# A graph network's x2 stage: an edge weight split into size and sign instead of a product per row tile

**Trace summary.** How to read it: one execution, slowest core, us unless ns; L and a number is a source line. 1 busy time by engine, 2 the same in 40 slices (tenths; PEclk the granted TensorE clock), 3 DMA queues, 4 the chain that set the end, 5 groups by cost and what they waited for, 6 DMA issues and landing times.

```text
span 5869.4 us, 119386 instructions
## 1 busy us (share of the span) xinstructions
PE 4985.1 (85%) x30754; PEld 3923.1 (67%) x30754; DVE 3932.0 (67%) x15299; ACT 2762.6 (47%) x7059; POOL 3390.4 (58%) x3207
## 2 busy tenths in 40 slices
PE   0699999999588888879999999999977777566666
PEld 0467767776467777767777777777777777555555
DVE  1365666556389999985555555555557778788888
ACT  0355555555289999981111111111123333388887
POOL 0677777777555555543333333333257777677776
PEclk9999999999799999999999999999989999899999
DMA  9666666666356666654343433444357777666666
GB/s 324 174 145 141 146 144 143 144 146 144 64 172 193 193 190 193 192 186 123 117 119 116 120 117 118 119 117 120 109 177 247 241 242 249 203 186 188 187 188 177
DMA packets 608213, 970.66 MB, mean 165 GB/s; under 512 B 157339, under 2 KB 260885, under 8 KB 607295
## 3 DMA queue, kind: packets, MB, share of 16 engines
q1 hardware_dynamic: 461156, 711.08, 38.4%
q0 software_dynamic: 145792, 206.63, 17.2%
q10 hardware_dynamic: 1147, 51.78, 2.6%
HBM read 683.58 MB, written 336.72 MB: 174 GB/s over the span
## 4 chain that ended last, share of the span: by engine, by line
PE 54%; DVE 15%; issue 12%; POOL 8%; DMA 6%; SPq 3%; ACT 2%; DVEq 1%; POOLq 0%; ACTq 0%
PE bank L1863 12%; PE bank L1868 12%; POOL rows L772 8%; PE bank_pair L1765 5%; PE bank L1774 3%; PE bank L1772 3%; PE bank_pair L1953 3%; DMA rows<-z,wgidx 3%; PE bank L1803 3%; PE bank L1773 3%; PE bank_pair L1792 3%; SPq L516 2%; DVE nstats L963 2%; DVE nt L1321 2%; DVE stats L963 2%
## 5 line engine op out<-in xcount | busy, mean ns | idle before, releaser
L772 POOL DMA_INDIRECT rows<-x,wgidx x1176 | 1131.1, 962 | 631.5 <-ACT xn L1453 303.0
L772 POOL DMA_INDIRECT rows<-h,wgidx x588 | 555.4, 944 | 1077.8 <-DVE wgidx L1277 916.7
L1561 ACT ACTIVATE nhid<-bank,gb 128x512 f32<-128x512 f32 x392 | 269.4, 687 | 1381.9 <-PE bank L1868 1381.9
L1290 DVE TENSOR_SCALAR eq<-node_no,win_key 128x352 fp32r<-128x352 f32 (+2 forms) x2352 | 757.8, 378 | 22.4 <-PE bank_pair L1934 19.2
L1934 PE MATMUL bank_pair<-rows,eq 128*128 128x128 f32 x4704 | 592.8, 287 | 207.5 <-DMA rows<-z,wgidx 122.5
L772 POOL DMA_INDIRECT rows<-z,wgidx x588 | 609.9, 1037 | 239.2 <-issue 162.4
L1863 PE MATMUL bank<-gw,nhid 128*128 128x128 f32 x6272 | 736.2, 276 | 1.8 <-issue 1.8
L1934 PEld LDWEIGHTS bank_pair<-rows,eq 128*128 128x128 f32 x4704 | 565.8, 200 | 234.6 <-issue 234.3
L1863 PEld LDWEIGHTS bank<-gw,nhid 128*128 128x128 f32 x6272 | 716.0, 192 | 3.4 <-issue 3.4
L1868 PE MATMUL bank<-nT,gw 128*128 128x512 f32 x1568 | 707.1, 594 | 0.0
L741 POOL DMA_INDIRECT rows<-in_x_dram,gidx x392 | 396.7, 1012 | 279.4 <-DVE gidx L1038 160.3
(11 more groups left out here) (205 smaller groups left out, 10704.2 us busy)
## 6 DMA issues: line engine op xcount, KB each, us to landing
na<-x SPq DMA_DIRECT2D x392, 256.0 KB
x<-nt SPq DMA_DIRECT2D x196, 256.0 KB
h<-no SPq DMA_DIRECT2D x196, 256.0 KB
na<-h SPq DMA_DIRECT2D x196, 256.0 KB
nb<-dinv_rows SPq DMA_DIRECT2D x196, 256.0 KB
z<-no SPq DMA_DIRECT2D x196, 256.0 KB
na<-z SPq DMA_DIRECT2D x196, 256.0 KB
nb<-x SPq DMA_DIRECT2D x196, 256.0 KB
```

The source lines that it names most:

```text
L772: pool.indirect_dma_start(rows4(t)[:, s, :], None, of, bass.IndirectOffsetOnAxis(ap=wgidx[:, t.slot(4), s:s + 1], axis=0))\
L1290: ins = V.tensor_scalar(reached(eq[:, t.slot(), s, :], s).bitcast(F32R), reached(node_no[:, :], s), win(win_key, t)[:, s:s + 1], None, ALU ...
L1561: S.activation(nhid[:, c, :], bank[1 + c][:, :], ACT.Relu, bias=gb1[:, c:c + 1]).then_inc(ghid_act, 1)
```

**Old kernel.**

| what | us |
|---|---|
| median of 3 runs | 5872.88 |
| lowest and highest run | 5863.38, 5880.49 |
| profiled execution, its own time | 5871.11 |
| its span | 5869.4 |
| TensorE busy in the span | 4985.1 (85%) |
| VectorE busy | 3932.0 (67%) |
| ScalarE busy | 2762.6 (47%) |
| GpSimd busy | 3390.4 (58%) |

**Task.**

```python
h = jnp.maximum(_layernorm(x, axis=-1), 0.0)
x = x + _L1_gnn_ref(h, edge_index, edge_weight, L1_gnn_W, L1_gnn_b)

# in _L1_gnn_ref
row, col = (edge_index[0], edge_index[1])
msgs = edge_weight[:, None] * x[row]
agg = jax.ops.segment_sum(msgs, col, num_segments=x.shape[0])
return agg @ W.T + b
```

**Patch.** The weight is split once, ahead of the stage, into a sign (+1 or -1, `win_sign`) and a size (kept in `win_w`). The size is multiplied into the scale of the normalisation, ahead of its bias, on VectorE; ScalarE's normalise then writes the weighted rows directly, and its second pass over the three tiles goes. The sign is multiplied into the one-hots by a second operation of the instruction that builds them. So that the count of edges stays a count, its product takes the signs in place of the ones; ScalarE copies them beside the rows. In the same stage, the reciprocal of the roots is written straight into the table of `dinv`, and the copy into that table goes.

```diff
...
@@ -938,7 +940,14 @@
                 dve.wait_ge(lag_psum, 2)
                 V.tensor_reduce(lag_min[:, :], bank[7][0:1, 0:128], AX.X, ALU.min).then_inc(start_steps, 1)
                 dve.wait_ge(start_steps, 43 + 2 * TILES)
+
+                V.tensor_scalar(win_sign[:, :, :], win_w[:, :, :], 0.0, 2.0, ALU.is_ge, ALU.mult).then_inc(start_steps, 1)
                 V.tensor_scalar(ascends[:, :], lag_min[:, :], 0.0, None, ALU.is_ge).then_inc(flag_ready, 1)
+                dve.wait_ge(start_steps, 44 + 2 * TILES)
+                V.tensor_scalar(win_sign[:, :, :], win_sign[:, :, :], -1.0, None, ALU.add).then_inc(start_steps, 1)
+                dve.wait_ge(start_steps, 45 + 2 * TILES)
+                V.tensor_tensor(win_w[:, :, :], win_w[:, :, :], win_sign[:, :, :], ALU.mult).then_inc(start_steps, 1)
+                dve.wait_ge(start_steps, 46 + 2 * TILES)
 
             def cols(t, n):
                 return t[:, bass.ds(n * 4, 4)]
...
@@ -1144,7 +1153,7 @@
             wlead = Steps(dve, wag.dve_lead, 6 + 1)
 
             xsteps = Steps(dve, n_x2.dve, 4)
-            xsteps2 = Steps(dve, x2_norm_steps, 3)
+            xsteps2 = Steps(dve, x2_norm_steps, 2)
 
             def x2_step(at):
                 new, old = at(0), at(1)
...
@@ -1168,10 +1177,9 @@
                 xsteps2.begin(t)
                 dve.wait_ge(nsd_ready, t.n + 1)
                 wait_past(dve, n_x2.result, t.n - 1)
-                xsteps2.inc(V.reciprocal(nrsd[:, s, :], nsd[:, s, :]))
+                xsteps2.inc(V.reciprocal(rstd_dinv[:, :, bass.ds(t.n * 4, 4)], nsd[:, s, :].rearrange("p (a k) -> p a k", a=2)))
                 xsteps2.wait()
-                xsteps2.inc(V.tensor_tensor(nrstd[:, s, :], nrsd[:, s, 0:4], nrsd[:, s, 4:8], ALU.mult))
-                xsteps2.inc(copy_cols(cols(dinv, t.n), nrsd[:, s, 4:8]))
+                xsteps2.inc(V.tensor_tensor(nrstd[:, s, :], cols(rstd_x2, t.n), cols(dinv, t.n), ALU.mult))
                 xsteps2.wait()
                 V.scalar_tensor_tensor(out=nnmr[:, s, :], in0=nmv[:, s, :, 0], scalar=-1.0, in1=nrstd[:, s, :],
                                        op0=ALU.mult, op1=ALU.mult).then_inc(x2_norm, 1)
...
@@ -1290,26 +1298,44 @@
                     ins = V.tensor_scalar(reached(eq[:, t.slot(), s, :], s).bitcast(F32R), reached(node_no[:, :], s), win(win_key, t)[:, s:s + 1], None, ALU.is_equal)
                 ins.then_inc(w.eq_ready, 1)
 
+            def signed_one_hot(w, t):
+
+                wait_past(dve, w.summed, t.n - 1)
+                for s in range(TILES):
+                    ins = V.tensor_scalar(reached(eq[:, t.slot(), s, :], s).bitcast(F32R), reached(node_no[:, :], s), win(win_key, t)[:, s:s + 1],
+                                          win(win_sign, t)[:, s:s + 1], ALU.is_equal, ALU.mult)
+                ins.then_inc(w.eq_ready, 1)
+
+            def weighted_scale_and_bias(e, steps, t, count):
+
+                dve.wait_ge(e.sd_ready, t.n + 1)
+                steps.inc(V.reciprocal(rstd[:, t.slot(), 0:count], sd[:, t.slot(), 0:count]))
+                steps.wait()
+                steps.inc(V.tensor_tensor(rstd[:, t.slot(), 0:count], rstd[:, t.slot(), 0:count], win(win_w, t), ALU.mult))
+                steps.wait()
+                V.scalar_tensor_tensor(out=nmr[:, t.slot(), 0:count], in0=mv[:, t.slot(), 0:count, 0], scalar=-1.0,
+                                       in1=rstd[:, t.slot(), 0:count], op0=ALU.mult, op1=ALU.mult).then_inc(e.norm_ready, 1)
+
             def window_stats(w, steps, t):
                 dve.wait_ge(w.gathered[t.slot(4)], 16 * TILES * (t.use(4) + 1))
                 row_stats(steps, TILES, lambda s: rows4(t)[:, s, :], stats, mv[:, t.slot(), :, :],
                           lambda: next_window_gidx(w, t)).then_inc(w.e.var_ready, 1)
 
             w1steps = Steps(dve, wag.dve, TILES)
-            w1steps2 = Steps(dve, wag.dve_lead, 1)
+            w1steps2 = Steps(dve, wag.dve_lead, 2)
 
             def w_x2_step(at):
                 new, one, two, four = at(0), at(1), at(2), at(4)
                 if one:
                     w1steps2.begin(one)
-                    scale_and_bias(wag, w1steps2, one, TILES)
+                    weighted_scale_and_bias(wag, w1steps2, one, TILES)
                     w1steps2.end()
                 if new:
                     w1steps.begin(new)
                     window_stats(w_x2, w1steps, new)
                     w1steps.end()
                 if two:
-                    one_hot(w_x2, two)
+                    signed_one_hot(w_x2, two)
                 if at(5):
                     x2_scale(at(5))
                 if four:
...
@@ -1589,19 +1615,16 @@
                 if at(1):
 
                     t = at(1)
-                    normalise(wag, t, TILES, ACT.Relu, xn2(t), rows4(t))
+                    act.wait_ge(wag.norm_ready, t.n + 1)
                     wait_past(act, w_x2.summed, t.n - 1)
-                    act.wait_ge(wag.xn_ready, t.n + 1)
-                    for s in range(TILES):
-                        ins = S.activation(xw[:, t.slot(), s, :], xn2(t)[:, s, :], ACT.Copy, scale=win(win_w, t)[:, s:s + 1])
-                    ins.then_inc(xw_ready, 1)
+                    S.activation(sign[:, t.slot(), :, :].bitcast(F32R), win(win_sign, t).rearrange("p (s a) -> p s a", a=1).to_broadcast([128, TILES, 2]), ACT.Copy)
+                    normalise(wag, t, TILES, ACT.Relu, xw[:, t.slot(), :, :], rows4(t))
                 if at(6):
                     h2_out(w_x2, at(6))
 
             def copy_dinv_rows():
 
                 act.wait_ge(dinv_turned, 1)
-                act.wait_ge(xw_ready, NODE_TURNS)
                 for b, count in ((0, 4), (1, 3)):
                     S.activation(xn[0:dinv_cols, 4 * b:4 * b + count, :], by4(bank[b][0:dinv_cols, :])[:, 0:count, :], ACT.Copy).then_inc(dinv_copied, 1)
 
...
@@ -1913,12 +1936,13 @@
                 t = at(2)
                 if t:
                     pe.wait_ge(wag.eq_ready, t.n + 1)
-                    pe.wait_ge(xw_ready, t.n + 1)
+                    pe.wait_ge(wag.xn_ready, t.n + 1)
                     sumsT(w_x2, t, xw[:, t.slot(), :, :])
+
 
                     for q in range(4):
                         for s in range(TILES):
-                            ins = T.matmul(bank[4 + t.slot(4)][:, 2 * q:2 * q + 2], eq[:, t.slot(), s, 128 * q:128 * q + 128].bitcast(F32R), ones[:, 0:2].bitcast(F32R),
+                            ins = T.matmul(bank[4 + t.slot(4)][:, 2 * q:2 * q + 2], eq[:, t.slot(), s, 128 * q:128 * q + 128].bitcast(F32R), sign[:, t.slot(), s, :].bitcast(F32R),
                                            start=(s == 0), stop=(s == TILES - 1))
                     ins.then_inc(w_x2.summed, 1)
                 if at(3):
```

More of the change, by code:

```diff
@@ L193, in build @@
         win_w = sb("win_w", [128, NODE_TURNS, TILES])
+        win_sign = sb("win_sign", [128, NODE_TURNS, TILES])
+        sign = sb("sign", [128, 2, TILES, 2])
         w1s, w1d = sb("w1s", [128, 256]), sb("w1d", [128, 256])
@@ L215, in build @@
         leader = sb("leader", [128, EP // 128], I32)
-        dinv = sb("dinv", [128, 4 * NODE_TURNS])
+        rstd_dinv = sb("rstd_dinv", [128, 2, 4 * NODE_TURNS])
+        rstd_x2, dinv = rstd_dinv[:, 0, :], rstd_dinv[:, 1, :]
         rows = sb("rows", [128, 2, 8, 128])
@@ L255, in build @@
         nsd = sb("nsd", [128, 2, 8])
-        nrsd = sb("nrsd", [128, 2, 8])
         nrstd = sb("nrstd", [128, 2, 4])
```

**Predicted.** The prediction took VectorE to set the pace of the x2 stage. From 5873 us it added 6 (product less copy) and 12 (one-hots, addresses) and subtracted 6 (ScalarE's relief): 5885 us, range 5850 to 5930.

**Outcome.** Change in run time: +2.2%.

The changed kernel took 6003.98 us (median of 4 runs, 5995.65 to 6007.55), the kernel before 5875.52 us beside it (4 runs). The ratio is 1.0218, with a 95% interval of 1.0206 to 1.0230: slower by 128 us. The loss lies in the x2 stage. From the first to the last product of the one-hots with the rows, the stage took 2616.3 - 1620.5 = 996 us before and 2750.2 - 1622.7 = 1128 us after, 132 us more, or 0.67 us in each of 196 turns.

The account below looks back on a forecast made before the run.

Parts of the forecast that it names:

- VectorE sets the pace of the stage: x2 stage: VectorE, busy 816.15 of 900 us with instructions almost end to end, sets the length of a turn.
- The relief: x2 stage: taking three products from ScalarE frees VectorE of its waits for the root, 6 us with the stage's ends.
- the allowance of 0.06 us a turn: VectorE, x2 stage: estimate for the one-hots' second operation and operand plus new operands' addresses and semaphore values, +12 us.
- The forecast's larger alternative: One-hots on VectorE lose half their rate: some 0.4 us a turn, 5960 us; no separate chance given.
- The dependent product: VectorE, behind the reciprocal: one added dependent step costs the distance from rstd to nmr, 0.18 us a turn.
- The removed copy: VectorE, between nrstd and nnmr: without the copy of dinv 0.33 us becomes 0.18 us, saving 0.15 us a turn.
- The net term of +0.03 us a turn: VectorE, x2 stage: added dependent product less removed copy of dinv, +6 us over 196 turns.
- The term for the set-up of the tables: Ahead of the x2 stage: three added passes over the tables run once while VectorE waits, 2 us at most.

**Why the prediction was wrong.**

**VectorE sets the pace of the stage: right.** With ScalarE's second pass alone removed from the kernel before, the kernel took 5871.47 us against 5871.31 us, and 152.6 us of ScalarE's time became waits. The relief was worth nothing that the runs can tell, where 6 us were forecast. Those 6 us were VectorE's waits for ScalarE's root, taken for what a full ScalarE costs; with ScalarE relieved they were still there, 5.5 us in 6 turns, each behind a stretch in which TensorE's clock was at its lower level.

**The main cause of the measured outcome** is the work that the change puts on VectorE. With the product by the weight's size and the second operand of the one-hots taken out together, and all the rest of the change kept, the kernel took 5877.25 us against 5874.01 us before (ratio 1.0004, 0.9994 to 1.0014), where the whole change took 6003.98 us.

**The step that failed is the allowance of 0.06 us a turn,** 12 us in all, for the second operand of the one-hots and for the addresses of all new operands together. No row stood behind it. The runs showed about 0.5 us a turn in its place, in four parts:

- The one-hots' second operand, 0.20 us. The median from the first one-hot to the next reciprocal rose from 0.85 to 1.13 us, and 0.20 us of that go when the one-hots are a single comparison. It is the operand with one value per partition that costs: with a constant in its place the rows of the one-hots are those of the single comparison, 430, 376 and 345 ns, in place of 512, 475 and 368. The forecast's larger alternative, 0.4 us a turn for half the rate lost, did not happen; the forecast's range, up to 5930 us, ended below the 5960 us that it gave for it.
- The address of the weights' column, 0.10 us. VectorE's sequencer computes it only after the wait for the reciprocal, so that step takes 0.28 us and not 0.18.
- The address of the table that the nodes' product now reads, 0.12 us: the product starts 0.34 us after its reciprocal where it started 0.23 us after it.
- The new destination of that reciprocal, in the same table, 0.09 us: with both pieces out the median from the first one-hot to it is 0.932 us, against 0.845 before.

With both pieces out the last two parts are still there, 0.16 us a turn in the mean; 0.14 us from the copy that went and 0.03 us less of waiting behind the nodes' bias make up for them, so they cost that kernel nothing.

**The dependent product, sized at 0.18 us: right for its own step, too small with its address.** Its own step takes 0.20 us. The 0.18 us were read from a step whose operands have fixed addresses, and with the address the distance from the reciprocal to the bias grew by 0.30 us a turn, from 0.185 to 0.488 us, 59 us over 196 turns. With the product alone taken out, 54 us came back.

**The removed copy, counted as 0.15 us saved: near for the copy, but it brought nothing.** From the nodes' product to their bias (nrstd to nnmr) 0.33 us became 0.20. The address of the table ate it: from their reciprocal to their bias the way went from 0.564 to 0.545 us only. The net term of +0.03 us a turn for the copy and the dependent product together was +0.28 us with their addresses.

**A term was missing.** VectorE's longer turn leaves TensorE idle for longer ahead of each turn's products (151.0 us of waits for the one-hots against 100.6 us, for fewer turns). Its granted clock in the stage falls from 0.99 to 0.93, and in some turns its products run near 1.2 GHz: six of them took 3.49 us, and 1.94 us in the next turn. ScalarE then gets its sums late, and VectorE, which sets the pace, waits for ScalarE's root: 21.9 us in 900 where it was 5.6, in 23 waits, one behind each of 23 stretches at the lower clock. With the product by the weight's size and the second operand both taken out, the clock is 0.99 again and these waits are 6.8 us. With the product alone added the stage grew by 87 us, with the one-hots alone changed by 78, with both by 132: some 30 us, by an estimate from the medians of VectorE's steps, are this effect, present with either piece, counted once. What exactly makes the clock fall in one turn and not in the next is not shown by these runs.

The term for the set-up of the tables (2 us at most) was of no consequence: its three passes took 1.7 us, they are still there with both pieces out, and that kernel is as fast as before.

**What to carry to other kernels.**

Before work is moved from one full engine to another, ask which of them sets the turn: here 153 us less of ScalarE's 831 busy us in 900 brought nothing, and half a microsecond more a turn on VectorE, busy for 816, was lost in full. On an engine whose program stands end to end, price a small instruction by its distance to what depends on it, and add for an address that depends on the loop's turn and for each further per-partition operand. A turn made longer on the pacing engine can also lower TensorE's clock and come back as a wait, so the cost of several small steps is not the sum of their durations.

**What the runs showed of the hardware.**

- A second operand with one value per partition cost a VectorE comparison of 352 or 384 columns 0.08 to 0.10 us, and one of 192 columns 0.02 us in its row (three in a turn together 0.20 us); a second operation with a constant cost none in those rows.
- An address that depends on the turn, computed behind a semaphore wait, put about 0.1 us between two dependent VectorE steps (0.28 in place of 0.18 us, 0.34 in place of 0.23 us; read from the traces, with no run at a fixed address).
- TensorE's clock in the stage was 0.99 with VectorE's turn at 5.12 us and 0.92 to 0.94 with turns from 5.55 to 5.79 us, with nothing changed in what TensorE itself computes but the operand that counts the edges.
- In the kernel before and after alike, VectorE waited for ScalarE's root only behind a stretch of TensorE at 1.2 GHz: 6 waits behind 6 stretches before, 23 behind 23 after, each wait ending 6.1 to 8.2 us after the clock fell.
